# More feed-forward tiles in the gather stage of a GNN and attention layer, in three turns each

## The chip, the cores and the metric

One core of one Trainium2 chip runs the whole kernel. The metric is device time in microseconds, from launch to end; the time before is 3133.36 us, the median of three runs (3133.0 to 3136.73). The engines are named as in the profile: PE (TensorE, matmuls; PEld is its weight loads), DVE (VectorE), ACT (ScalarE), POOL (GpSimd), SP (SyncE, which here only issues transfers).

## The reference

The layer has 6250 nodes of 512 values, 100,000 edges sorted by target, and eight experts. Three branches are added and a mixture of experts follows:

```python
xn = _layernorm(x)
agg = segment_sum(xn[col], row)                      # edges: gather rows, add by node
gnn = relu(xn @ self_w.T + self_b + agg @ neigh_w.T + neigh_b)
# mix: flow attention over all nodes, then a feed-forward part
x1 = xn + flow_attention(layernorm(xn, g1, be1))     # ends with o @ Wo + bo
mix = x1 + gelu(layernorm(x1, g2, be2) @ W1 + b1) @ W2 + b2
x = x + gnn + mix
x = x + moe(layernorm(x))                            # 8 experts, the best 2 per node
```

The kernel takes xn @ neigh_w.T before the gather (it calls the result y) and starts the sums by node from xn @ self_w.T plus biases. What is gathered by edge is a row of y, 512 values (2 KB).

## The kernel before, in words

Nodes lie in 49 tiles of 128. The work goes through stages; all engines meet at the end of each. Two stages matter here.

The front stage (lines 1300 to 1526, `stages(e, FRONT, ...)`) does the attention's last products and the feed-forward part, tile by tile, for the first FRONT = 15 tiles: q scaled and turned (`turn_q`), products with the attention's matrix (`attention`), y and its statistics, y turned (`turn_y`), first products with W1, Gelu, hidden values turned, second products with W2, the sum, and a store of the tile to `xm_d`. Each product is made in split precision: ACT copies the rounded high half out of PSUM, DVE subtracts it to get the low half (`low_q`, `low_u`, `low_hidden`), and PE multiplies high by high, high by low, low by high. Beside this, POOL scatters the last 68 lists of edge records in this stage, and ACT issues loads that fill `agg`, the sums by node: AGG_FIRST large ones of AGG_SIZE = 7 tiles (1.8 MB) ahead of its first tile (L1416), the rest as single tiles, two a turn (L1449, `load_agg`). SP waits for all of them before the stage ends.

The gather stage (lines 1530 to 1829) has 139 turns of six gathers. For each, POOL fetches 128 rows of y by an indirect DMA (L1628), into buffers of two turns: turn t waits for the matmul of turn t - 2. DVE makes the turn's six one-hot tables in one operation (`hot`, L1716), one turn ahead. PE multiplies one-hot and rows (L1639, fp32, written as two records), and DVE adds the product to the tile of `agg` that the gather belongs to (`add`, L1731). The adds are in a chain: each waits for the one before.

Into these turns the remaining FUSED = 34 feed-forward tiles are woven, one tile in STEPS = 4 turns, with one PSUM bank (PM) for all of a tile's products and transposes. The place of each step is written out by hand: on PE in `spread(t, s, {j: step})`, on DVE in `turn(t, s, {j: step})`, where j says after which of the turn's six matmuls or adds the step stands. Each engine runs its own program in that order. ACT does the copies, the square root and the Gelu in the order of a tile; SP loads the next tile's rows and stores the finished one. The three turns that are left at the end hold gathers alone.

In the trace AL (L1745) is the low half of q and then of the turned y, HLf that of the hidden values; PM<-wmix is the attention, PM<-w_hi,AH the first products, PM<-w_hi,HHf the second ones.

Of the kernel before, what the change touches and what calls it, by code (L numbers as in the profile page):

```python
# [81 lines left out]
def gps_layer_kernel(nc, x, src, dst, self_wT, self_b, neigh_wT, neigh_b, Wq, bq, Wk, bk, Wv, bv, Wo, bo,  # L82
# [145 lines left out]
    with top:  # L228
# [3 lines left out]
        SCAT_TURNS = EJ // SCAT  # L232
        SCAT_A, SCAT_B, SCAT_C = 2, 18, 22
        SCAT_E, SCAT_LAST = 4, 17
        FUSED = 34
        FRONT = TILES - FUSED
        STEPS = 4
        assert FUSED * STEPS < ETILES // GRP
        assert SCAT_E * SCAT_LAST == SCAT * (SCAT_TURNS - SCAT_A - SCAT_B - SCAT_C)
        assert SCAT * SCAT_TURNS == EJ  # L240
# [1074 lines left out]
        flows = [f_slot, scat, x_in, xn_in, qs_in, xm_out, f_qs, f_tq, f_qh, f_ql, f_po, f_xnb, f_y, f_st, f_mv, f_dev, f_rs,  # L1315
                 f_tu, f_uh, f_ul, f_ph, f_hb, f_hg, f_th, f_hh, f_hl, f_pf, f_sum, f_xm]

        AGG_FIRST, AGG_SIZE, AGG_LOADS = 3, 7, 2
        AGG_REST = TILES - AGG_FIRST * AGG_SIZE
        assert AGG_REST % AGG_LOADS == 0 and AGG_REST // AGG_LOADS < FRONT  # L1320

# [250 lines left out]
        def woven(e, tile):  # L1572


            with e.Fori(0, FUSED - 1, 1) as m:
                tile(m)
            tile(FUSED - 1)

        with nc.Block() as block:

# [51 lines left out]
            @block.tensor  # L1632
            def _(e):
                def spread(t, s, steps={}):
                    e.wait_ge(f_hot.sem, f_hot.after(t))
                    for j in range(GRP):
                        e.wait_ge(g_in[j].sems[s], g_in[j].after(t, s))
                        e.wait_ge(f_add.sem, f_add.after(t - 1, j + 1))
                        e.matmul(PA[j][:, :], onehot[s][:, j, :], gathered[s][j][:, :], start=True, stop=True)\  # L1639
                            .then_inc(f_emm.sem, 1)  # L1640
                        if j in steps:
                            steps[j]()

                def turn_q(m):
                    e.wait_ge(f_qs.sem, f_qs.after(m))
                    e.wait_ge(f_xm.sem, f_xm.after(m - 1))
                    for c in range(C):
                        mm = e.transpose(PMT[:, c, :], QS[:, c * P:(c + 1) * P], ident[:, :])  # L1648
                    mm.then_inc(f_tq.sem, 1)

                def attention(m):
                    e.wait_ge(f_ql.sem, f_ql.after(m))
                    split_products(e, PM[:, :], AH, AL, wmix_hi, wmix_lo, C).then_inc(f_po.sem, 1)

                def turn_y(m):
                    e.wait_ge(f_y.sem, f_y.after(m))
                    for c in range(C):
                        mm = e.transpose(PMT[:, c, :], Y[:, c * P:(c + 1) * P], ident[:, :])
                    mm.then_inc(f_tu.sem, 1)

                def first_products(m):
                    e.wait_ge(f_ul.sem, f_ul.after(m))
                    split_products(e, PM[:, 0:HID], AH, AL, w1_hi, w1_lo, C).then_inc(f_ph.sem, 1)

                def turn_hidden(m):
                    e.wait_ge(f_hg.sem, f_hg.after(m))
                    for c in range(HC):
                        mm = e.transpose(PMT[:, c, :], HB[:, c * P:(c + 1) * P], ident[:, :])
                    mm.then_inc(f_th.sem, 1)

                def second_products(m):
                    e.wait_ge(f_hl.sem, f_hl.after(m))
                    split_products(e, PM[:, :], HH, HL, w2_hi, w2_lo, HC).then_inc(f_pf.sem, 1)

                def tile(m):
                    spread(m * STEPS, 0, {2: lambda: turn_q(m)})
                    spread(m * STEPS + 1, 1, {0: lambda: attention(m), 3: lambda: turn_y(m)})
                    spread(m * STEPS + 2, 0, {1: lambda: first_products(m), 5: lambda: turn_hidden(m)})
                    spread(m * STEPS + 3, 1, {3: lambda: second_products(m)})

                woven(e, tile)
                for t in range(FUSED * STEPS, turns):
                    spread(t, t % 2)

            @block.scalar
            def _(e):
                def tile(m):
                    e.wait_ge(f_tq.sem, f_tq.after(m))
                    e.wait_ge(f_ph.sem, f_ph.after(m - 1))
                    e.activation(AH[:, :, :], PMT[:, :, :], ACT.Copy).then_inc(f_qh.sem, 1)  # L1690
                    e.wait_ge(f_tu.sem, f_tu.after(m))
                    e.wait_ge(f_po.sem, f_po.after(m))
                    e.activation(AH[:, :, :], PMT[:, :, :], ACT.Copy).then_inc(f_uh.sem, 1)
                    e.wait_ge(f_mv.sem, f_mv.after(m))
                    e.wait_ge(f_rs.sem, f_rs.after(m - 1))
                    e.activation(sc[:, :], mv[:, 1:2], ACT.Sqrt, bias=eps_c).then_inc(f_dev.sem, 1)
                    e.wait_ge(f_hb.sem, f_hb.after(m))
                    e.activation(HB, HB, ACT.Gelu).then_inc(f_hg.sem, 1)
                    e.wait_ge(f_th.sem, f_th.after(m))
                    e.wait_ge(f_pf.sem, f_pf.after(m - 1))  # L1700
                    e.activation(HH[:, :, :], PMT[:, 0:HC, :], ACT.Copy).then_inc(f_hh.sem, 1)

                woven(e, tile)

            @block.vector
            def _(e):
# [41 lines left out]
                def low_q(m):  # L1748
                    e.wait_ge(f_ph.sem, f_ph.after(m - 1))
                    low(AL, PMT[:, :, :], AH, f_qh, f_ql, m)  # L1750
# [46 lines left out]
                def turn(t, s, steps={}, ahead=True):  # L1797
                    if ahead:
                        hot(t + 1, 1 - s)
                    values = buckets(t)  # L1800
                    for j in range(GRP):
                        add(t, j, values[j])
                        if j in steps:
                            steps[j]()

                def tile(m, last=False):
                    turn(m * STEPS, 0, {4: lambda: low_q(m)})
                    turn(m * STEPS + 1, 1, {1: lambda: y_of(m), 2: lambda: y_statistics(m), 4: lambda: sum_up(m),
                                            5: lambda: low_u(m)})
                    if last:  # L1810
                        turn(m * STEPS + 2, 0, {2: lambda: bias(m)})
                        turn(m * STEPS + 3, 1, {1: lambda: low_hidden(m), 5: lambda: mixed(m)})
                    else:
                        turn(m * STEPS + 2, 0, {2: lambda: bias(m), 4: lambda: scaled_q(m + 1)})
                        turn(m * STEPS + 3, 1, {1: lambda: low_hidden(m), 3: lambda: xn_with_bias(m + 1),
                                                5: lambda: mixed(m)})

                hot(0, 0)
                scaled_q(0)
                xn_with_bias(0)  # L1820
                with e.Fori(0, FUSED - 1, 1) as m:
                    tile(m)
                tile(FUSED - 1, last=True)
                for t in range(FUSED * STEPS, turns):
                    turn(t, t % 2, ahead=t + 1 < turns)
        Ds.close()
# [702 lines left out]
```

## Time and profile before

| | |
|---|---|
| median of three runs | 3133.36 us |
| the profiled execution | 3134.59 us |
| its span, first to last instruction | 3132.8 us |
| PE busy, DVE busy, POOL busy over the span | 2737.0, 2203.0, 2003.3 us |
| granted TensorE clock, mean | 0.926 |
| front stage | about 1209 to 1347 us |
| gather stage | about 1348 to 2437 us |

An execution takes a little longer than its span. The profile's page sums over the whole program; what a stage is limited by is read from views that are cut to its stretch. Times are counted from the span's start.

### The profile page before, as it was taken

How to read it: one execution, taken by the hardware profiler on the slowest of the kernel's cores; microseconds unless marked ns; L12 is line 12 of the kernel's file. 1: busy time of each engine (PE TensorE's matmuls, PEld its weight loads, DVE VectorE, ACT ScalarE, POOL GpSimd, SP SyncE). 2: the span in 40 equal slices, each digit the busy share in tenths (PEclk: the TensorE clock that was granted, in tenths of full speed). 3: DMA queues.
4: the chain of work that ended last, by engine and by line, in shares of the span. 5: the costliest groups of instructions: out<-in, count | busy, mean ns of one | idle time of the engine just before them, and what ended most of it. 6: DMA issues, size and time to landing. Idle time of an engine off the chain costs nothing. (4 is left out here: it accounts for less than half of the span.)

```text
span 3132.8 us, 43904 instructions
## 1 busy us (share of the span) xinstructions
PE 2737.0 (87%) x11446; PEld 1866.3 (60%) x11447; DVE 2203.0 (70%) x3541; ACT 739.1 (24%) x1253; POOL 2003.3 (64%) x2393
## 2 busy tenths in 40 slices
PE   4959999979977887979999999999998797898898
PEld 1427888854646775734444444444443695687787
DVE  9944555546646664858888888888887889566566
ACT  1003333311101113711111111111111453333333
POOL 0057777757777764657777777777776431566665
PEclk8879999999998898989999999999999556999999
DMA  3314444454655665667777777777778773676564
GB/s 108 114 31 152 153 153 152 154 182 157 230 192 187 229 203 182 206 190 240 242 237 246 235 242 238 240 238 239 242 235 198 253 256 103 223 268 214 185 204 152
DMA packets 284505, 618.95 MB, mean 198 GB/s; under 512 B 58226, under 2 KB 63355, under 8 KB 284434
## 3 DMA queue, kind: packets, MB, share of 16 engines
q0 software_dynamic: 120416, 316.67, 33.5%
q1 hardware_dynamic: 134448, 249.22, 23.4%
q10 hardware_dynamic: 29570, 52.20, 4.8%
q8 instruction: 32, 0.52, 0.1%
q14 instruction: 39, 0.32, 0.0%
HBM read 462.17 MB, written 161.39 MB: 199 GB/s over the span
## 5 line engine op out<-in xcount | busy, mean ns | idle before, releaser
L1628 POOL DMA_INDIRECT gathered<-y_d,table x834 | 811.0, 972 | 260.0 <-issue 189.9
L212 POOL DMA_INDIRECT rec_d<-rec,to x782 | 781.0, 999 | 229.8 <-issue 227.7
L1639 PE MATMUL PA<-gathered,onehot 128*128 128x512 f32 x1668 | 757.8, 596 | 27.0 <-DMA gathered<-y_d,table 25.0
L1731 DVE TENSOR_TENSOR agg<-agg,PA 128x512 f32 x834 | 570.8, 684 | 209.5 <-PE PA L1639 136.6
L1639 PEld LDWEIGHTS PA<-gathered,onehot 128*128 128x128 f32 x1668 | 305.7, 191 | 342.0 <-issue 265.4
L2469 DVE TENSOR_TENSOR ZLm<-PTZm,ZHm 128x512 fp32r<-128x512 f32 x112 | 77.5, 692 | 146.4 <-ACT ZHm L2443 146.4
L206 POOL COPY to<-place_i 128x17 int32 (+3 forms) x59 | 13.3, 226 | 228.2 <-DVE place_i L607 171.7
L2358 POOL DMA_INDIRECT ZX<-zx_d,from_m x112 | 121.6, 1085 | 29.8 <-issue 22.0
L2398 PE MATMUL PHm<-e_hi,ZHm 128*128 x448 | 136.2, 304 | 3.1 <-DVE ZLm L2469 2.5
L1716 DVE TENSOR_TENSOR onehot<-PC,row_f 128x768 f32<-128x768 f32 x139 | 132.0, 950 | 0.0
L2398 PE MATMUL PHm<-e_hi,ZLm 128*128 x448 | 126.3, 282 | 0.0
L2398 PE MATMUL PHm<-e_lo,ZHm 128*128 x448 | 126.2, 282 | 0.0
L1889 POOL TENSOR_TENSOR XMp<-XMp,b_rows 128x512 f32<-128x512 f32 x49 | 63.7, 1301 | 80.1 <-DMA XMp<-xm_d 80.1
L1126 DVE TENSOR_REDUCE dots<-QA 128x56 f32<-128x3584 f32 x28 | 108.6, 3877 | 0.1
L1111 DVE TENSOR_TENSOR SOc<-PW,bias_self 128x512 f32<-128x512 f32 x49 | 33.8, 689 | 104.5 <-PE PW L177 104.5
L1690 ACT ACTIVATE AH<-PM 128x512 fp32r<-128x512 f32 x34 | 20.3, 597 | 366.2 <-PE PM L1648 366.2
L734 DVE SCALAR_TENSOR_TENSOR V<-PB_v,r_all,bias_all 128x512 f32<-128x512 f32 x49 | 36.8, 751 | 99.2 <-PE PB_v L177 99.2
L2437 ACT ACTIVATE HBm<-HBm,w_m 128x256 f32<-128x256 f32 x112 | 57.1, 510 | 203.7 <-DVE HBm L2463 203.7
L2416 PE MATMUL PYm<-e_hi,HHm 128*128 x224 | 97.2, 434 | 8.4 <-DVE HLm L2489 4.0
L2407 PE MATMUL PTZm<-ident,ZX 128*128 128x128 f32 x448 | 71.9, 285 | 36.1 <-DMA ZX<-zx_d,from_m 35.5
L729 DVE SCALAR_TENSOR_TENSOR KT<-PB_k,r_all,bias_all 128x512 f32<-128x512 f32 x49 | 36.8, 751 | 92.3 <-PE PB_k L177 92.3
L1037 ACT ACTIVATE XHc<-PTc 128x512 fp32r<-128x512 f32 x49 | 29.2, 596 | 307.3 <-PE PTc L950 307.2
(454 smaller groups left out, 6684.4 us busy)
## 6 DMA issues: line engine op xcount, KB each, us to landing
Qc<-q_d SPq DMA_DIRECT2D x14, 1792.0 KB, 14.2
Kc<-k_d SPq DMA_DIRECT2D x14, 1792.0 KB, 11.0
gathered<-y_d,table POOLq DMA_INDIRECT x834, 3.8
xn_d<-XN SPq DMA_DIRECT2D x49, 256.0 KB, 3.2
q_d<-Q SPq DMA_DIRECT2D x49, 256.0 KB, 2.0
k_d<-K SPq DMA_DIRECT2D x49, 256.0 KB
v_d<-V SPq DMA_DIRECT2D x49, 256.0 KB, 2.0
XNc<-xn_d ACTq DMA_DIRECT2D x49, 256.0 KB
```

The lines of the kernel that those rows point to most:

```text
L212: e.indirect_dma_start(dest, bass.IndirectOffsetOnAxis(to[s][0:rows, j:j + 1], 0), rec[s][0:rows, 2 * j:2 * j + 2], None).then_inc(scat.se ...
L1126: e.tensor_reduce(dots[s][:, :, i * H:(i + 1) * H], heads(QA), AX.X, ALU.add)\
L1628: e.indirect_dma_start(gathered[t % 2][j][:, :], None, y_d, bass.IndirectOffsetOnAxis(table[:, GRP * t + j, 0:1], 0))\
L1639: e.matmul(PA[j][:, :], onehot[s][:, j, :], gathered[s][j][:, :], start=True, stop=True)\
L1716: e.tensor_tensor(onehot[s][:, :, :], PC[:, :].unsqueeze(1).broadcast_to([P, GRP, P]), row_f[:, bass.ds(GRP * t, GRP)].unsqueeze(2).broadc ...
L1731: e.tensor_tensor(rows, rows, PA[j][:, :], ALU.add).then_inc(f_add.sem, 1)
L1889: e.tensor_tensor(XM[s][:, :], XM[s][:, :], b2_rows[:, :], ALU.add).then_inc(f_xb.sem, 1)
L2358: e.indirect_dma_start(ZX[s][:, :], None, table, bass.IndirectOffsetOnAxis(from_m[:, s:s + 1], 0))\
L2398: mm = e.matmul(PH[s % 2][:, 0:HID], a[:, s % 2, c, :], b[:, bass.ds(n, 1), c, :].rearrange("p e n -> p (e n)"), start=(c == 0 and i == 0) ...
L2407: mm = e.transpose(PTZ[s % 2][:, c, :], ZX[s][:, c * P:(c + 1) * P], ident[:, :])
L2416: mm = e.matmul(PY[s % 2][:, :], a[:, s % 2, m, :], b[:, bass.ds(n, 1), m, :].rearrange("p e n -> p (e n)"), start=(m == 0 and i == 0), st ...
L2469: e.tensor_tensor(ZL[:, s % 2, :, :], PTZ[s % 2][:, :, :], ZH[:, s % 2, :, :].bitcast(F32), ALU.subtract).then_inc(f_zl.sem, 1)
```

## The change

FUSED goes from 34 to 44, so FRONT from 15 to 5, and STEPS from 4 to 3: 44 tiles take 132 turns, and seven turns of gathers alone follow. All places of the steps on PE and DVE are new. With an odd number of turns a tile begins on buffer 0 or 1 in turn, so the loops run over two tiles (`odd`). AGG_FIRST goes from 3 to 7: all 49 tiles of `agg` are loaded by seven large transfers that ACT issues ahead of its first tile, and no single loads are left.

```diff
-        FUSED = 34
+        FUSED = 44
         FRONT = TILES - FUSED
-        STEPS = 4
+        STEPS = 3
...
-        AGG_FIRST, AGG_SIZE, AGG_LOADS = 3, 7, 2
+        AGG_FIRST, AGG_SIZE, AGG_LOADS = 7, 7, 2
...
         def woven(e, tile):
-            with e.Fori(0, FUSED - 1, 1) as m:
-                tile(m)
-            tile(FUSED - 1)
+            with e.Fori(0, FUSED - 3, 2) as m:
+                tile(m, 0)
+                tile(m + 1, 1)
+            tile(FUSED - 2, 0)
+            tile(FUSED - 1, 1)
...
             # PE
-                def tile(m):
-                    spread(m * STEPS, 0, {2: lambda: turn_q(m)})
-                    spread(m * STEPS + 1, 1, {0: lambda: attention(m), 3: lambda: turn_y(m)})
-                    spread(m * STEPS + 2, 0, {1: lambda: first_products(m), 5: lambda: turn_hidden(m)})
-                    spread(m * STEPS + 3, 1, {3: lambda: second_products(m)})
+                def tile(m, odd):
+                    spread(m * STEPS, odd, {1: lambda: turn_q(m), 3: lambda: attention(m)})
+                    spread(m * STEPS + 1, 1 - odd, {0: lambda: turn_y(m), 3: lambda: first_products(m)})
+                    spread(m * STEPS + 2, odd, {0: lambda: turn_hidden(m), 3: lambda: second_products(m)})
...
             # DVE
-                def tile(m, last=False):
-                    turn(m * STEPS, 0, {4: lambda: low_q(m)})
-                    turn(m * STEPS + 1, 1, {1: lambda: y_of(m), 2: lambda: y_statistics(m), 4: lambda: sum_up(m),
-                                            5: lambda: low_u(m)})
...
-                        turn(m * STEPS + 2, 0, {2: lambda: bias(m), 4: lambda: scaled_q(m + 1)})
-                        turn(m * STEPS + 3, 1, {1: lambda: low_hidden(m), 3: lambda: xn_with_bias(m + 1),
-                                                5: lambda: mixed(m)})
+                def tile(m, odd, last=False):
+                    turn(m * STEPS, odd, {2: lambda: low_q(m), 4: lambda: y_of(m), 5: lambda: y_statistics(m)})
+                    turn(m * STEPS + 1, 1 - odd, {0: lambda: sum_up(m), 2: lambda: low_u(m), 4: lambda: bias(m),
+                                                  5: lambda: None if last else scaled_q(m + 1)})
+                    turn(m * STEPS + 2, odd, {1: lambda: low_hidden(m),
+                                              2: lambda: None if last else xn_with_bias(m + 1), 5: lambda: mixed(m)})
```

## Rows read from the trace of the kernel before

**Rows 1.** Sums by stretch: length, busy us by engine, granted clock, DMA share, GB/s.

```profile
1370.00:2420.00 1050.00, 957.12 (x2982) 492.56 (x2980) 852.94 (x1392) 164.45 (x237) 798.88 (x822) 1.00 0.78 237
...
1399.50:1403.00 3.50, 3.18 (x6) 1.87 (x7) 0.69 (x1) 0.00 (x0) 2.59 (x4) 0.51 0.77 247
```

**Rows 2.** The page's costliest groups: POOL's gathers, busy, mean ns, idle before.

```profile
L1628 POOL DMA_INDIRECT gathered<-y_d,table x834 | 811.0, 972 | 260.0 <-issue 189.9
```

**Rows 3.** Waits from 1456 to 2376 us: total us, times, longest us.

```profile
DVE agg L1731 <- PE PA L1639: 100.1, 150, 1.8
...
PE PM L177 <- DVE AL L1745: 50.5, 60, 0.9
...
PE PM L177 <- DVE HLf L1745: 27.6, 30, 0.9
```

**Rows 4.** Timeline of PE over one tile: start, length, instruction, idle before, releaser.

```profile
1709.07 0.50 PE L177 MATMUL PM<-wmix_hi,AH 128*128 128x512 f32 x1 [0.94 <-DVE AL L1745]
...
1711.98 2.73 PE L1639 MATMUL PA<-gathered,onehot 128*128 128x512 f32 x6
...
1719.34 0.39 PE L177 MATMUL PM<-w_hi,AH 128*128 128x256 f32 x1 [0.75 <-DVE AL L1745]
...
1720.82 3.60 PE L1639 MATMUL PA<-gathered,onehot 128*128 128x512 f32 x8
...
1728.98 0.50 PE L177 MATMUL PM<-w_hi,HHf 128*128 128x512 f32 x1 [0.92 <-DVE HLf L1745]
...
1730.48 4.45 PE L1639 MATMUL PA<-gathered,onehot 128*128 128x512 f32 x10
...
1739.75 0.50 PE L177 MATMUL PM<-wmix_hi,AH 128*128 128x512 f32 x1 [0.94 <-DVE AL L1745]
```

**Rows 5.** The gather matmuls' line, turns 0 to 132: duration, first and last start.

```profile
L1639 PE MATMUL PA<-gathered,onehot x1585: 589/593/1217, 1358.0 to 2376.7; 128*128 128x512 f32 x199
```

**Rows 6.** Timeline of DVE over the same tile.

```profile
1703.09 0.95 DVE L1716 TENSOR_TENSOR onehot<-PC,row_f 128x768 f32<-128x768 f32 x1
1703.96 0.68 DVE L1731 TENSOR_TENSOR agg<-agg,PA 128x512 f32 x1
...
1713.15 0.69 DVE L1731 TENSOR_TENSOR agg<-agg,PA 128x512 f32 x1 [1.84 <-PE PA L1639]
...
1714.35 0.68 DVE L1731 TENSOR_TENSOR agg<-agg,PA 128x512 f32 x1
...
1715.88 0.69 DVE L1731 TENSOR_TENSOR agg<-agg,PA 128x512 f32 x1
1716.79 0.69 DVE L1731 TENSOR_TENSOR agg<-agg,PA 128x512 f32 x1 [0.23 <-DVE agg L1731]
...
1718.60 0.68 DVE L1745 TENSOR_TENSOR AL<-PM,AH 128x512 fp32r<-128x512 f32 x1
...
1721.98 0.69 DVE L1731 TENSOR_TENSOR agg<-agg,PA 128x512 f32 x1 [0.32 <-PE PA L1639]
...
1723.18 0.68 DVE L1731 TENSOR_TENSOR agg<-agg,PA 128x512 f32 x1
...
1727.90 0.69 DVE L1731 TENSOR_TENSOR agg<-agg,PA 128x512 f32 x1 [0.23 <-DVE agg L1731]
1728.51 0.42 DVE L1745 TENSOR_TENSOR HLf<-PM,HHf 128x256 fp32r<-128x256 f32 x1
```

**Rows 7.** Timeline of PE near the gather stage's begin: its longest pause there.

```profile
1399.82 1.22 PE L1639 MATMUL PA<-gathered,onehot 128*128 128x512 f32 x1 [2.50 <-DMA gathered<-y_d,table]
```

**Rows 8.** The line that ends the front stage: duration ns, first and last start.

```profile
L1325 POOLq EVENT_SEMAPHORE  x2: 17/17/17, 1347.0 to 1347.1; - x2
...
L1325 POOLq DRAIN  x1: 5601/5601/5601, 1313.4 to 1313.4; - x1
```

**Rows 9.** Timeline of ACT in the front stage: issue of loads behind three large ones.

```profile
1219.70 8.59 ACTq L1449 DMA_DIRECT2D agg<-self_d  x2
```

**Rows 10.** Timeline of SP in the front stage: the first tile's store.

```profile
1249.28 0.36 SPq L1348 DMA_DIRECT2D xm_d<-XMe  x1
```

More of the change, by code:

```diff
@@ L1686, in _, with tile @@
             def _(e):
-                def tile(m):
+                def tile(m, odd):
                     e.wait_ge(f_tq.sem, f_tq.after(m))
@@ L1804, in turn @@
                             steps[j]()
-                def tile(m, last=False):
-                    turn(m * STEPS, 0, {4: lambda: low_q(m)})
-                    turn(m * STEPS + 1, 1, {1: lambda: y_of(m), 2: lambda: y_statistics(m), 4: lambda: sum_up(m),
-                                            5: lambda: low_u(m)})
[L1810 to L1813, printed above, removed]
-                        turn(m * STEPS + 2, 0, {2: lambda: bias(m), 4: lambda: scaled_q(m + 1)})
-                        turn(m * STEPS + 3, 1, {1: lambda: low_hidden(m), 3: lambda: xn_with_bias(m + 1),
-                                                5: lambda: mixed(m)})
+                def tile(m, odd, last=False):
[4 more added lines that the diff above has]
+                                              2: lambda: None if last else xn_with_bias(m + 1), 5: lambda: mixed(m)})
                 hot(0, 0)
@@ L1820, in _ @@
                 xn_with_bias(0)
-                with e.Fori(0, FUSED - 1, 1) as m:
-                    tile(m)
-                tile(FUSED - 1, last=True)
+                with e.Fori(0, FUSED - 3, 2) as m:
+                    tile(m, 0)
+                    tile(m + 1, 1)
+                tile(FUSED - 2, 0)
+                tile(FUSED - 1, 1, last=True)
                 for t in range(FUSED * STEPS, turns):
```

## The prediction, made before the changed kernel ran

> **What bounds the kernel now.** I read the page's slices first, to find the stage that the change rewrites. It is the gather stage (834 row gathers, one PE matmul and one DVE add each), from about 1348 us to 2437 us; the front stage stands before it, from 1209 us. Then I took the sums over the gather stage. There PE is busy 957 of 1050 us at the full clock, DVE 853 and POOL 799 [rows 1]. The three are near one another, so a busy share doesn't say which sets the pace, and I went on to the waits. POOL never stands longer than its own 0.31 us between two gathers: 811.0 busy and 260.0 idle over 834 make 1.28 us each [rows 2]. PE waits for one thing alone, and three times a tile: 60 waits for AL and 30 for HLf in 30 tiles, none over 0.9 us; DVE in turn waits for PE's gather matmuls [rows 3]. So PE and DVE pace each other. A low half (AL, HLf) is made by DVE only after it has come through the adds that stand before it in its program; PE's products wait for the low half, and DVE's next add waits for the gather matmul behind those products.
>
> The timeline of one tile shows this as three legs, from the start of one product group to that of the next: attention 1709.07, first products 1719.34, second products 1728.98, and the next attention at 1739.75 [rows 4]. They are 10.27, 9.64 and 10.77 us, 30.68 us for a tile of four turns. The first 33 tiles took 1358.0 to 2376.7 [rows 5], 1018.7 us: 33 x 30.68 = 1012.4, and 6.3 us of starting up.
>
> **The gather stage.** A tile keeps all its own work and stands in three turns instead of four: six gathers, matmuls and adds and one hot table fewer to hide it. There are 44 tiles instead of 34 (132 woven turns instead of 136). The new places of the steps decide what DVE has to run through in each leg, so I build the three legs again from pieces of the old one.
>
> The pieces on PE [rows 4]: attention to the matmul behind it 2.91 (1709.07 to 1711.98), first products 1.48 (1719.34 to 1720.82), second 1.50 (1728.98 to 1730.48). From that matmul's start to its add on DVE 1.17 (1711.98 to 1713.15 in [rows 6]). The pieces on DVE [rows 6]: add, another operation, add 1.20 (1713.15 to 1714.35); root and bias between two adds also 1.20 (1721.98 to 1723.18); add and statistics to the next operation 1.53 (1714.35 to 1715.88); add to add 0.91 (1715.88 to 1716.79); hot table to add 0.87; add to a low half 0.61 (1727.90 to 1728.51). From a low half's start to PE's products 0.74 (AL, 1718.60 to 1719.34) or 0.47 (HLf, 1728.51 to 1728.98).
>
> Leg 1, attention to first products. The attention now stands behind matmul 3 of the first turn, so DVE's add 4 comes after it; then y, add 5, statistics, hot, add 0, sum, add 1, add 2, low_u: 2.91 + 1.17 + 1.20 + 1.53 + 0.87 + 1.20 + 0.91 + 0.61 + 0.74 = 11.14. Leg 2, first to second products: add 4, root and bias, add 5, scaled q, hot, add 0, add 1, low hidden: 1.48 + 1.17 + 1.20 + 1.20 + 0.87 + 0.91 + 0.61 + 0.47 = 7.91. Leg 3, second products to the next attention: add 4, add 5, the mixed sum, hot, add 0, add 1, add 2, low_q: 1.50 + 1.17 + 0.91 + 1.20 + 0.87 + 1.82 + 0.61 + 0.74 = 8.82. A tile takes 27.87 us.
>
> What PE itself has to do is less. A gather matmul is two records 0.43 apart (eight records span 3.60, the last one 0.59 [rows 4, 5]), 0.86 each. In leg 1 PE has 2.91 + 6 x 0.86 and four transposes (0.44, an estimate: each has a quarter of such a record's columns), 8.5 us, and waits 2.6 us; the like sums give waits of about 0.7 in leg 2 and 1.7 in leg 3. The whole of PE's own work is 18 x 0.86 + 5.89 + 1.1 = 22.5 us a tile. Of the ten tiles added none is hidden, since the new legs are not filled by POOL (18 x 1.28 = 23.1 us a tile) nor by PE. ACT's copies and Gelu and SP's loads for the next tile lie beside DVE's stretches, so I charge nothing for them: in leg 2 PE may stand for the Gelu ahead of the hidden transposes, since bias begins only behind add 4, but DVE still has four operations before the low half by then. If that cover were gone, the Gelu's and the copy's lengths (under 1 us together) would come on the leg. One price is open: hot to add behind the statistics, 0.87 here, which could be as long as one more operation (0.60) or 0; over 44 tiles that is 0 to 26 us, and I keep 0.87, from the only row of that kind.
>
> **The clock.** In the old woven stretch no wait is over 0.9 us and the clock is whole (1.00 over 1370 to 2420) [rows 1, 3]. The one pause of 2.50 us ends at 1399.82 [rows 7], and the granted clock is 0.51, the lower of its two levels (1.2 GHz), from 1399.5 to 1403.0 [rows 1], before it is back at 2.4 GHz. Leg 1's pause of 2.6 us (2.5 by the profile's modelled ends) is of that length and returns with every tile. PE comes back at half rate for up to 3.2 us, which loses up to 1.6 us, and the first products and the matmul behind them (1.48 + 0.86) take it on leg 2's path. The bounds are 0 and 1.6 a tile; I take 1.0, on the upper side, since the pause equals the row's. So 28.87 us a tile.
>
> The Trainium skill, "TensorE: Matmul & The Clock Gate", section "HAM oscillation — how this bites in real kernels", has groups of matmuls each start at the lower clock again, when the wait between them is long enough. By that rule each tile would pay the whole price, and it speaks against this change; the trace agrees at its one long pause.
>
> Woven part after: 44 x 28.87 + 6.3 = 1276.6 us against 1018.7, so +257.9. Behind turn 132 both kernels run out on the last 42 gathers; there the old one still has a tile (turns 132 to 135), the new one has none. I leave that end as it is, give or take 4 us.
>
> **The front stage.** Ten of 15 tiles leave it. What is then late is POOL: its last scatter of records has landed at 1313.4 and its drain lasts 5.60 us, to 1319.0; the stage ended at 1347.0 [rows 8]. So 28.0 us go, if the five tiles and the seven loads are done by 1319. The loads are 49 tiles of 256 KB as before, 12.8 MB, but all issued by ACT ahead of its first tile. After three of them ACT already stood: the two issues that follow take 8.59 us from 1219.70 [rows 9]. Four more are 7.3 MB; at 237 GB/s [rows 1] that holds ACT for 31 us, to about 1251. The first store came 21.0 us after ACT's release (1249.28 [rows 10] against 1228.29); a tile took at most (1347.0 - 1249.28) / 14 = 7.0. So the fifth tile is stored by about 1251 + 21 + 28 = 1300. It stays under POOL with some 19 us to spare; without that cover the 28 us shrink by what is over.
>
> **Sum.** The profiled execution took 3134.59 us (span 3132.8): 3134.6 + 257.9 - 28.0 = 3364.5. The median of the runs is 1.2 us lower than that execution, so 3363.
>
> **Rivals.**
> 1. The clock stays whole, because the pause comes out a little shorter: 44 x 27.87 + 6.3 = 1232.6, which gives 3319. For it: one row alone shows the drop. Against it: the pause is as long. Chance 0.28.
> 2. The waits keep their old size, and a tile only loses a turn's six matmuls: 30.68 - 5.15 = 25.53; 44 x 25.53 + 6.3 - 1018.7 = +110.9, so 3216. For it: three waits a tile are what there is now. Against it: DVE's stretch in leg 1 has lost only adds that PE also lost. Chance 0.09.
> 3. The other side: DVE's low halves are ready when PE comes, and POOL's issue sets the pace, 23.1 us a tile: 44 x 23.1 + 6.3 - 1018.7 = +4, and with the front 3110. It decides as soon as a tile takes less than 23.65 us ((1018.7 + 28.0 - 6.3) / 44). For it: PE's own 22.5 us and POOL's 23.1 both leave room. Against it: DVE's order would have to be broken, as each low half stands behind two or three adds whose matmuls end just before. Chance 0.08.
> 4. The loads hold ACT beyond 1319 and the front stage gives nothing back: 3364 + 28 = 3391. Against it the 19 us to spare. Chance 0.05.
> 5. Every tile pays the full 1.6 us of half clock: 44 x 29.47 + 6.3 gives +284.3, and 3390 in all. It is the upper end of the forecast, and I count its 0.15 apart.
>
> **How the numbers follow.** The forecast, 3363, holds 0.35 by itself, with 3340 to 3380. Rivals 1, 4 and 5 lie within 3280 to 3415 (the low end is rival 1 with the pieces 0.9 us a tile shorter, the high end rival 5 with hot's open price); these together are 0.83. Less than 0.2% (6 us), which is about what the measurement can tell from no change, would need a tile of 23.5 to 23.8 us, between rival 3 and all others: 0.02. Faster is rival 3 and a rest, 0.09; slower 0.89.
>
> **What would show it.** In the changed kernel's timeline the attention should begin about every 28 to 29 us; PE should wait for AL twice a tile, about 2.6 us before the first products and 1.7 before the attention, and under 1 us for HLf; POOL should wait for PE. The granted clock over the woven stretch should fall under 1.00, in short pieces behind the longer AL wait. POOL's drain should end the front stage near 1319. The prediction is wrong if PE's waits for AL stay near 0.9 us, or if PE waits for gathers. It is off in one term if the clock stays at 1.00.

## The result, and the profile after

The changed kernel takes 3375.13 us (median of four runs, 3372.63 to 3380.81), the kernel before, timed beside it, 3133.18 (3132.2 to 3136.73). The ratio is 1.0775, with a 95% interval of 1.0762 to 1.0789. It is slower, by 242 us, and 12 us slower than forecast. The profiled execution took 3375.62 us (span 3373.9, mean granted clock 0.911).

The rows of after follow in the order of the rows of before. First the sums by stretch, with the columns of [rows 1]: the woven stretch, and one stretch of half clock.

```profile
1340.00:2560.00 1220.00, 1003.95 (x3142) 526.69 (x3142) 833.80 (x1405) 199.88 (x289) 720.41 (x746) 0.96 0.64 196
1931.30:1934.70 3.40, 3.40 (x13) 2.70 (x13) 0.15 (x1) 0.00 (x0) 0.00 (x0) 0.50 0.44 146
```

Against [rows 1] every engine is less busy: PE 82% instead of 91%, DVE 68% instead of 81%, POOL 59% instead of 76%, and the clock is 0.96 instead of 1.00. All engines got idler at once, so none of them sets the pace by its own work. The page's group of POOL's gathers and the waits from 1456 to 2376 us (total, times, longest) say the same, and answer [rows 2, 3]:

```profile
L1630 POOL DMA_INDIRECT gathered<-y_d,table x834 | 805.0, 965 | 542.9 <-PE PA L1641 381.3
```

```profile
POOL gathered L1630 <- PE PA L1641: 273.5, 224, 4.5
...
DVE agg L1732 <- PE PA L1641: 270.8, 228, 3.8
...
PE PM L177 <- DVE AL L1746: 146.8, 63, 3.4
...
PE PM L177 <- DVE HLf L1746: 15.4, 31, 0.7
```

POOL now stands for PE (542.9 us idle instead of 260.0). PE's waits for AL have grown from 50.5 to 146.8 us at the same count of two a tile, and the longest from 0.9 to 3.4.

The timeline of PE over one tile answers [rows 4]:

```profile
1918.87 0.50 PE L177 MATMUL PM<-wmix_hi,AH 128*128 128x512 f32 x1 [1.52 <-DVE AL L1746]
...
1921.78 2.74 PE L1641 MATMUL PA<-gathered,onehot 128*128 128x512 f32 x6
...
1930.90 0.39 PE L177 MATMUL PM<-w_hi,AH 128*128 128x256 f32 x1 [3.37 <-DVE AL L1746]
...
1933.34 3.42 PE L1641 MATMUL PA<-gathered,onehot 128*128 128x512 f32 x6
...
1937.24 2.74 PE L1641 MATMUL PA<-gathered,onehot 128*128 128x512 f32 x6
1940.42 0.51 PE L177 MATMUL PM<-w_hi,HHf 128*128 128x512 f32 x1 [0.44 <-DVE HLf L1746]
...
1949.43 0.51 PE L177 MATMUL PM<-wmix_hi,AH 128*128 128x512 f32 x1 [1.62 <-DVE AL L1746]
```

The legs of this tile are 12.03, 9.52 and 9.01 us. The first products run in the half-clock stretch shown above, and the six records of gathers behind them begin in it: the products take 2.44 us to the first gather, and the six records 3.42, where six take 2.74 at the full clock (the other two such lines). Counted from the same view over all tiles, leg 1 has a mean of 11.71 (11.72 with the first tile). Leg 2 is 7.87 in the 16 tiles without half clock and 9.41 in the 28 with it, and leg 3 is 8.89. From attention to attention a tile takes 29.51 us (43 intervals).

Up to turn 132 the gather matmuls run from 1321.0 to 2619.2, 1298.3 us against 1018.7 in [rows 5]:

```profile
L1641 PE MATMUL PA<-gathered,onehot x1585: 590/592/1214, 1321.0 to 2619.2; 128*128 128x512 f32 x199
```

The front stage ends when POOL's drain ends, as [rows 8] answered for before; then ACT's issue of the large loads and SP's first and fifth store, which answer [rows 9, 10]:

```profile
L1325 POOLq EVENT_SEMAPHORE  x2: 17/17/17, 1309.9 to 1310.0; - x2
...
L1325 POOLq DRAIN  x1: 5601/5601/5601, 1304.2 to 1304.2; - x1
```

```profile
1211.95 24.90 ACTq L1416 DMA_DIRECT2D agg<-self_d  x5
1236.96 0.60 ACT L1433 ACTIVATE QH<-PTQ 128x512 fp32r<-128x512 f32 x1 [24.92 <-issue]
```

```profile
1264.48 0.34 SPq L1348 DMA_DIRECT2D xm_d<-XMe  x1
...
1285.67 0.33 SPq L1348 DMA_DIRECT2D xm_d<-XMe  x1
```

The budget of the two profiles, +241.1 us of span, is: the gathers up to turn 132 +279.6; the front stage, from its first load to its end, 102.6 us instead of 135.6, so -32.9; from turn 132 to the last add -2.1; the stages ahead -4.2; and less than a microsecond besides. The stages ahead are the same instructions in all thirteen profiles of this study, and the front stage's first load is issued anywhere between 1207.3 and 1213.1. That isn't all scatter: the nine kernels with five tiles in front lie at 1207.3 to 1210.4, the four with fifteen at 1211.2 to 1213.1. Why the same instructions end some 3 us sooner is open.

### The profile page after: what moved, and what is told of

It reads as the page before. It is cut to its first block and busy times, and to the rows that moved or that the text cites. A ratio compares the mean times of both kernels' runs of the same rounds, so it can differ in the third digit from the quotient of the medians.

```text
span 3373.9 us, 43621 instructions
## 1 busy us (share of the span) xinstructions
PE 2797.0 (83%) x11446; PEld 1879.0 (56%) x11447; DVE 2195.1 (65%) x3541; ACT 733.5 (22%) x1248; POOL 1993.5 (59%) x2393
## 5 line engine op out<-in xcount | busy, mean ns | idle before, releaser
L1630 POOL DMA_INDIRECT gathered<-y_d,table x834 | 805.0, 965 | 542.9 <-PE PA L1641 381.3
L1641 PE MATMUL PA<-gathered,onehot 128*128 128x512 f32 x1668 | 799.7, 616 | 50.1 <-DMA gathered<-y_d,table 47.8
L1641 PEld LDWEIGHTS PA<-gathered,onehot 128*128 128x128 f32 x1668 | 316.3, 200 | 359.5 <-issue 302.8
L177 PE MATMUL PM<-w_hi,AH 128*128 128x256 f32 x176 | 59.6, 339 | 134.3 <-DVE AL L1746 134.3
L177 PEld LDWEIGHTS PM<-w_hi,AH 128*128 128x128 f32 x176 | 37.9, 216 | 170.8 <-DVE AL L1746 170.8
L177 PE MATMUL PM<-wmix_hi,AH 128*128 128x512 f32 x176 | 74.3, 422 | 67.5 <-DVE AL L1746 67.5
L1691 ACT ACTIVATE AH<-PM 128x512 fp32r<-128x512 f32 x44 | 26.3, 597 | 401.8 <-PE PM L1650 401.8
L1694 ACT ACTIVATE AH<-PM 128x512 fp32r<-128x512 f32 x44 | 26.3, 597 | 383.9 <-PE PM L1660 383.9
L2435 ACT ACTIVATE HBm<-HBm,w_m 128x256 f32<-128x256 f32 x112 | 57.1, 510 | 203.9 <-DVE HBm L2461 203.9
```

Source lines behind the costliest of these rows:

```text
L177: last = eng.matmul(bank, a[:, c, :], b[:, c, :], start=(c == 0 and a is hi and b is whi), stop=(c == n - 1 and a is lo))
L1630: e.indirect_dma_start(gathered[t % 2][j][:, :], None, y_d, bass.IndirectOffsetOnAxis(table[:, GRP * t + j, 0:1], 0))\
```

## The experiments

The kernel before was timed anew with each group of experiments (3133.15, 3127.89 and 3127.59 us), so kernels of different groups are compared by their ratios to it. Tiles and legs are counted as above.

### The three-turn weave with 34 tiles

```diff
-        FUSED = 44
+        FUSED = 34
-        AGG_FIRST, AGG_SIZE, AGG_LOADS = 7, 7, 2
+        AGG_FIRST, AGG_SIZE, AGG_LOADS = 3, 7, 2
```

> The weave of three turns a tile alone: 34 tiles woven and 15 in front as before, loads as before. Theory (the chain from step to step sets 29.51 us a tile, measured in the changed kernel, whatever the number of tiles): 34 tiles take 102 turns in 34 x 29.51 = 1003.3 us, the 30 turns up to turn 132 run plain at 7.55 us each = 226.5, together 1229.8 against 1018.7 before, so about 3133 + 211 = 3344 us (3335 to 3355), with some 20 to 24 stretches of half clock. Rival (the ten additional tiles are the cost, not their pace): within 20 us of before, 3133 to 3153.

Measured 3345.05 us, ratio 1.0679 (1.0659 to 1.0699), in the theory's band. The legs are 11.71, 7.85 or 9.45, and 8.96, with half clock in 22 of 34 tiles, so the pace of a tile is that of the changed kernel. It is the pace, not the number of tiles, that costs: with ten tiles fewer in the gathers, and the front stage long again, only some 30 us are saved. The waits from 1456 to 2336 us:

```profile
PE PM L177 <- DVE AL L1746: 140.5, 60, 3.5
PE PM L177 <- DVE HLf L1746: 15.0, 30, 0.7
```

### The low halves one add earlier

```diff
-  turn(m * STEPS, odd, {2: lambda: low_q(m), 4: lambda: y_of(m), 5: lambda: y_statistics(m)})
-  turn(m * STEPS + 1, 1 - odd, {0: lambda: sum_up(m), 2: lambda: low_u(m), 4: lambda: bias(m),
+  turn(m * STEPS, odd, {1: lambda: low_q(m), 4: lambda: y_of(m), 5: lambda: y_statistics(m)})
+  turn(m * STEPS + 1, 1 - odd, {0: lambda: sum_up(m), 1: lambda: low_u(m), 4: lambda: bias(m),
...
-  turn(m * STEPS + 2, odd, {1: lambda: low_hidden(m),
+  turn(m * STEPS + 2, odd, {0: lambda: low_hidden(m),
```

> The changed kernel with the three subtractions that make a low half each placed one add earlier in DVE's order. Theory (each leg is a chain of DVE instructions in which an add of about 0.9 us stands ahead of the step that the products wait for): the legs 11.71, 7.87 and 8.89 lose up to 0.91 each, less where ScalarE's copy then becomes the last to come; TensorE's pause before the first products shrinks from 2.8 to about 1.9 and the half clock (0.98 us a tile) goes with it: about 26 us a tile and 3375 - 44 x 3.5 = 3221 us; 3265 if the half clock stays. Rival (the copies on ScalarE, not the order on DVE, set the legs): 3375 within 10.

Measured 3275.92 us, ratio 1.0461 (1.0444 to 1.0479), 98 us under the changed kernel by the ratios. The legs became 10.80, 6.98 (without half clock) and 8.20, that is 0.91, 0.89 and 0.69 shorter: an add taken out of DVE's stretch comes off the leg, and the rival falls. The expectation that the clock recovers with the shorter pause fell too. The stretches of half clock rose from 28 to 35, although the pause before the first products is now 1.85 or 2.45 us. The line of PE that ends the pause, and the sums over the stretch that follows:

```profile
1802.06 0.38 PE L177 MATMUL PM<-w_hi,AH 128*128 128x256 f32 x1 [1.85 <-DVE AL L1746]
```

```profile
1803.20:1806.60 3.40, 3.40 (x9) 1.85 (x8) 1.04 (x3) 0.00 (x0) 0.60 (x1) 0.50 0.51 175
```

### The statistics one add earlier

```diff
-  turn(m * STEPS, odd, {2: lambda: low_q(m), 4: lambda: y_of(m), 5: lambda: y_statistics(m)})
+  turn(m * STEPS, odd, {2: lambda: low_q(m), 4: lambda: (y_of(m), y_statistics(m))})
```

> The changed kernel with the statistics of y one add earlier, so that an add, not the aggregate of the statistics, stands ahead of the next comparison with the row numbers (hot). The same instructions lie in the same leg. Theory (the load of the six bucket numbers starts only behind the aggregate's wait, and its 0.82 or 1.41 us come late for the next add): the leg attention to first products loses the 0.57 us by which it exceeded the forecast, 44 x 0.57 = 25 us, 3350 (3340 to 3355); if the shorter pause also keeps the clock whole, 43 more, 3307. Rival (the comparison costs that behind any instruction): 3375 within 5.

This and the next but one test the step of the forecast that was off, so first the rows of the changed kernel that raised the question. DVE's timeline in the tile shown above, and DVE's load of the six bucket numbers there:

```profile
1925.48 0.18 DVE L1773 BATCH_NORM_AGGREGATE mv_f<-stats_f 128x2 f32<-128x6 f32 x1
...
1925.70 0.96 DVE L1717 TENSOR_TENSOR onehot<-PC,row_f 128x768 f32<-128x768 f32 x1
1927.45 0.69 DVE L1732 TENSOR_TENSOR agg<-agg,PA 128x512 f32 x1 [0.79 <-PE PA L1641]
```

```profile
L1722 DVEq TENSOR_LOAD <-bucket_of_tile x1: 1412/1412/1412, 1925.8 to 1925.8; - x1
```

From hot to add are 1.75 us, where the forecast put 0.87. The profile names PE as the releaser, but PE's matmul had long been done: it is the last of the six records that start at 1921.78 and end at 1924.52. What the add waits for is its address. DVE's sequencer begins the load of the numbers at 1925.8, after hot (1925.70), which itself stood behind the aggregate's wait, and the load takes 1.41 us. In the tile before it took 0.82 and hot to add 1.15. The load is the short one in even turns (counted from 0) and the long one in odd turns, so with three turns a tile the two alternate from tile to tile.

Measured 3352.38 us, ratio 1.0702 (1.0685 to 1.072), 23 us under the changed kernel by the ratios. The size is as expected, its parts are not. Leg 1 is 11.52, only 0.19 shorter instead of 0.57, which is 8 us; most of the rest is the clock, with half clock in 23 tiles instead of 28. Two tiles' rows show why:

```profile
1892.00 0.95 DVE L1717 TENSOR_TENSOR onehot<-PC,row_f 128x768 f32<-128x768 f32 x1
1892.86 0.68 DVE L1732 TENSOR_TENSOR agg<-agg,PA 128x512 f32 x1
...
1919.98 0.95 DVE L1717 TENSOR_TENSOR onehot<-PC,row_f 128x768 f32<-128x768 f32 x1
1921.37 0.69 DVE L1732 TENSOR_TENSOR agg<-agg,PA 128x512 f32 x1 [0.43 <-issue]
```

With an add ahead of hot the load begins 0.27 us before hot instead of 0.10 behind it. The short load is then covered (0.86), the long one is not (1.39). So the load is late here too, and the experiment did not take the whole price away.

### One gather's matmul three times in the pause

```diff
-  e.matmul(PA[j][:, :], onehot[s][:, j, :], gathered[s][j][:, :], start=True, stop=True)\
-      .then_inc(f_emm.sem, 1)
+  for _ in range(3 if j in again else 1):
+      mm = e.matmul(PA[j][:, :], onehot[s][:, j, :], gathered[s][j][:, :], start=True, stop=True)
+  mm.then_inc(f_emm.sem, 1)
...
-  spread(m * STEPS + 1, 1 - odd, {0: lambda: turn_y(m), 3: lambda: first_products(m)})
+  spread(m * STEPS + 1, 1 - odd, {0: lambda: turn_y(m), 3: lambda: first_products(m)}, (3,))
```

> The changed kernel with one gather's matmul in TensorE's pause before the first products given three times in place of once (the same product into the same bank), so that some 1.7 of the 2.8 us of waiting are filled and DVE's adds wait for nothing new. Theory (the 28 stretches of half clock come from this pause and cost 1.54 us each, 0.98 us a tile): the stretches in the gathers go, 28 x 1.54 = 43 us, 3332 (3325 to 3345). Rival A (the stretches have another cause, or cost nothing at the end): 28 stretches stay, 3375 within 5. Rival B (TensorE's own work sets the end): 44 x 1.7 = 75 us more, 3450.

Measured 3332.74 us, ratio 1.0642 (1.0624 to 1.0659), 42 us under the changed kernel, with more work on PE. There is no stretch of half clock left in the woven part, leg 2 is 7.89 in all tiles, and legs 1 and 3 are unchanged (11.72 and 8.90). The waits from 1456 to 2376 us and the sums from 1456 to 2256:

```profile
PE PM L177 <- DVE AL L1747: 95.3, 65, 1.7
```

```profile
1456.00:2256.00 800.00, 699.53 (x2242) 359.66 (x2240) 565.39 (x954) 135.96 (x196) 486.79 (x505) 1.00 0.66 202
```

Filling the pause before the first products takes the half clock away, and the half clock costs 28 x 1.54 = 43 us. Both rivals fall.

### The bucket numbers a turn early

```diff
+  early = []
...
-  values = buckets(t)
+  values = early.pop() if early else buckets(t)
...
-  turn(m * STEPS, odd, {2: lambda: low_q(m), 4: lambda: y_of(m), 5: lambda: y_statistics(m)})
+  turn(m * STEPS, odd, {2: lambda: low_q(m), 3: lambda: early.append(buckets(m * STEPS + 1)),
+                        4: lambda: y_of(m), 5: lambda: y_statistics(m)})
```

> The changed kernel with the six bucket numbers of a tile's second turn loaded in its first turn, behind the fourth add, where DVE waits two us for TensorE anyway; the statistics stay where they are. Theory (all of the 0.57 us by which the leg attention to first products exceeded the forecast is the load of the numbers behind the aggregate): from hot to add 0.87 in every tile, the leg 11.1, 44 x 0.57 = 25 us, 3350 (3343 to 3356) if the share of half clock stays; the clock alone can move this by up to 43 more, as its stretches did not get fewer where the pause was 1.85 us. Rival (the aggregate itself delays the comparison): the leg stays 11.7, 3375 within 5.

Measured 3324.69 us, ratio 1.0629 (1.0611 to 1.0646), 46 us under the changed kernel by the ratios. Hot to add is 0.87 in all 34 tiles counted, and leg 1 has a mean of 11.14, the forecast's sum to the hundredth:

```profile
1936.22 0.18 DVE L1773 BATCH_NORM_AGGREGATE mv_f<-stats_f 128x2 f32<-128x6 f32 x1
...
1936.43 0.96 DVE L1717 TENSOR_TENSOR onehot<-PC,row_f 128x768 f32<-128x768 f32 x1
1937.30 0.68 DVE L1732 TENSOR_TENSOR agg<-agg,PA 128x512 f32 x1
```

The statistics stand where they stood, so the aggregate itself delays nothing, and the late load is the whole of the 0.57. That is 25 us; most of the other 21 come from the clock, which falls in 16 tiles instead of 28.

### Other places for the steps

```diff
-  spread(m * STEPS, odd, {1: lambda: turn_q(m), 3: lambda: attention(m)})
-  spread(m * STEPS + 1, 1 - odd, {0: lambda: turn_y(m), 3: lambda: first_products(m)})
-  spread(m * STEPS + 2, odd, {0: lambda: turn_hidden(m), 3: lambda: second_products(m)})
+  spread(m * STEPS, odd, {1: lambda: turn_q(m), 5: lambda: attention(m)})
+  spread(m * STEPS + 1, 1 - odd, {1: lambda: turn_y(m), 5: lambda: first_products(m)})
+  spread(m * STEPS + 2, odd, {2: lambda: turn_hidden(m), 5: lambda: second_products(m)})
...
-  turn(m * STEPS, odd, {2: lambda: low_q(m), 4: lambda: y_of(m), 5: lambda: y_statistics(m)})
-  turn(m * STEPS + 1, 1 - odd, {0: lambda: sum_up(m), 2: lambda: low_u(m), 4: lambda: bias(m),
-                                5: lambda: None if last else scaled_q(m + 1)})
-  turn(m * STEPS + 2, odd, {1: lambda: low_hidden(m),
-                            2: lambda: None if last else xn_with_bias(m + 1), 5: lambda: mixed(m)})
+  turn(m * STEPS, odd, {0: lambda: low_q(m), 5: lambda: y_of(m)})
+  turn(m * STEPS + 1, 1 - odd, {0: lambda: y_statistics(m), 1: lambda: low_u(m), 4: lambda: bias(m),
+                                5: lambda: None if last else xn_with_bias(m + 1)})
+  turn(m * STEPS + 2, odd, {0: lambda: low_hidden(m), 1: lambda: sum_up(m),
+                            2: lambda: None if last else scaled_q(m + 1), 3: lambda: mixed(m)})
```

> The changed kernel with the same 44 tiles in three turns, but other places: TensorE's products behind the sixth gather of their turn rather than the fourth, the transposes behind the second, second and third; on DVE the low halves behind the first, second and first add, the statistics off the leg from attention to the first products, the sum and the scaling in the third turn. Theory (the legs, not the number of instructions, made the three-turn tile long; with some six gathers of room between DVE's step and TensorE's the software queue's pace decides, 3 x 7.68 = 23.05 us a tile as before): the 132 turns take about 1014 to 1020 us again, the front stage keeps its 33 us, so 3133 - 33 = 3100 (3090 to 3110), no half clock in the gathers. Rival (three turns do not hold a tile's chain through one bank of PSUM at all): at least 26 us a tile, 3375 - 44 x 3.5 = 3221 or more.

Measured 3092.04 us, ratio 0.9884 (0.9868 to 0.9901): faster than both kernels, with the same instructions as the changed one. A tile takes 23.04 us. The timeline of PE over one tile, without waits in front of the products; POOL's group on the page; and its waits from 1456 to 2336 us:

```profile
1814.15 0.50 PE L177 MATMUL PM<-wmix_hi,AH 128*128 128x512 f32 x1
...
1822.61 0.62 PE L177 MATMUL PM<-w_hi,AH 128*128 128x256 f32 x1
...
1829.33 0.80 PE L177 MATMUL PM<-w_hi,HHf 128*128 128x512 f32 x1
...
1836.87 0.51 PE L177 MATMUL PM<-wmix_hi,AH 128*128 128x512 f32 x1
```

```profile
L1630 POOL DMA_INDIRECT gathered<-y_d,table x834 | 809.8, 971 | 260.2 <-issue 171.9
```

```profile
POOL gathered L1630 <- issue: 141.4, 464, 0.3
...
POOL gathered L1630 <- PE PA L1641: 68.9, 226, 0.3
```

POOL is back at [rows 2] (811.0 busy and 260.0 idle there), with no wait over 0.3 us. So a tile's whole chain does fit into three turns through one bank. What it needed is room between the transposes and the products they feed (four, four and three gathers, instead of two, three and three), and DVE's steps early in that room.

The expectation of no half clock was missed: three stretches of 3.4 us are left in the woven part, from 1768.0, 1996.7 and 2136.7, each at a pause of PE of 2.2 to 2.7 us in front of a gather's matmul. The first of them:

```profile
1767.06 1.13 PE L1641 MATMUL PA<-gathered,onehot 128*128 128x512 f32 x2 [2.69 <-DMA gathered<-y_d,table]
```

### PE's half and DVE's half alone

First PE's three lines of the faster version, with DVE's as in the changed kernel:

```diff
-  spread(m * STEPS, odd, {1: lambda: turn_q(m), 3: lambda: attention(m)})
+  spread(m * STEPS, odd, {1: lambda: turn_q(m), 5: lambda: attention(m)})
...
```

> TensorE's half of the faster version alone: the changed kernel with the products behind the sixth gather of their turn and the transposes behind the second, second and third; DVE's order as in the changed kernel. Theory (the room between DVE's step and TensorE's is what counts, from whichever side it is opened): DVE's fifth add no longer stands behind attention, which takes one gather and one add, 1.2 + 0.6 us, out of the leg to the first products (11.7 to about 9.9); the other two legs come near what TensorE itself needs for them (six gathers 5.15, products 1.4, transposes 0.2 to 0.4, so 6.8 and 7.0 to 7.6): about 24.3 a tile, 25.3 with the half clock, 3375 - 44 x 4.2 to 5.2 = 3146 to 3190. Rival (TensorE's places alone make the faster version): 3092 within 8.

Measured 3163.63 us, ratio 1.0119 (1.0102 to 1.0135). Legs 10.18, 6.45 (8.12 in nine tiles with half clock) and 7.78, 24.77 a tile. Of its 44 pauses before the first products 21 are about 1.8 us long, and the nine drops follow nine of these. Two of the 21, and the sums over what follows, with a drop and without (granted clock 0.51 and 1.00):

```profile
1493.01 0.38 PE L177 MATMUL PM<-w_hi,AH 128*128 128x256 f32 x1 [1.81 <-DVE AL L1746]
...
1543.07 0.39 PE L177 MATMUL PM<-w_hi,AH 128*128 128x256 f32 x1 [1.81 <-DVE AL L1746]
```

```profile
1493.90:1497.30 3.40, 3.40 (x10) 2.09 (x9) 2.66 (x6) 0.42 (x1) 0.41 (x2) 0.51 0.53 165
1543.00:1546.40 3.40, 3.33 (x17) 2.37 (x18) 2.96 (x7) 0.42 (x1) 1.51 (x2) 1.00 0.74 243
```

Then DVE's lines, with PE's as in the changed kernel:

```diff
-  turn(m * STEPS, odd, {2: lambda: low_q(m), 4: lambda: y_of(m), 5: lambda: y_statistics(m)})
+  turn(m * STEPS, odd, {0: lambda: low_q(m), 5: lambda: y_of(m)})
...
```

> DVE's half of the faster version alone: the changed kernel with DVE's order of that version, TensorE's places as in the changed kernel. Theory: the low halves come one or two adds earlier and the statistics leave the leg to the first products, which takes 0.9 + 0.6 us of DVE and the late numbers out of it, but y now waits for one add more behind attention; about 24.5 to 26 a tile, 3375 - 44 x 3.5 to 5 = 3155 to 3220. Rival A (DVE's order alone makes the faster version): 3092 within 8. Rival B (y's later place costs what the rest gives): 3375 within 15.

Measured 3174.2 us, ratio 1.0153 (1.0136 to 1.017). Legs 9.99, 6.98 and 8.04, 25.02 a tile, no half clock. Both times lie in their theories' ranges, and the rivals fall. Each half alone gives some 200 us of the 284 that the two profiles differ by, and neither reaches POOL's pace. Both sides of the handover open the same room, and only together do they open enough in leg 1, which with either half is still 1.4 to 1.6 us longer than the 8.59 of the faster version.

### The faster version with 34 tiles

Both sides' places are those of the faster version.

```diff
-        FUSED = 44
+        FUSED = 34
-        AGG_FIRST, AGG_SIZE, AGG_LOADS = 7, 7, 2
+        AGG_FIRST, AGG_SIZE, AGG_LOADS = 3, 7, 2
```

> The faster version with 34 tiles woven, 15 in front and the loads of before. Theory (with the room in the legs three turns a tile go at the software queue's pace, so that the weave itself gains and loses nothing, and the faster version's whole gain over the kernel before is the front stage that ends 33 us earlier with five tiles): the kernel before within 0.3%, ratio 0.997 to 1.003. Rival (the three-turn weave is itself quicker, and the ten tiles add nothing): ratio about 0.989.

Measured 3122.02 us, ratio 0.9979 (0.997 to 0.9989). It lies in the theory's band, though the interval leaves out 1: the weave itself is worth some 0.2%. In the profiles the gathers take 1008.8 us to turn 132 instead of 1018.7, but 63.4 us from there to the last add instead of 57.1. Most of the faster version's 1.2% is the front stage.

### The loads alone, and the loads taken back

The kernel before with seven large loads, and none inside the front stage:

```diff
-        AGG_FIRST, AGG_SIZE, AGG_LOADS = 3, 7, 2
+        AGG_FIRST, AGG_SIZE, AGG_LOADS = 7, 7, 2
-                    if not (isinstance(t, int) and t >= AGG_REST // AGG_LOADS):
+                    if AGG_REST and not (isinstance(t, int) and t >= AGG_REST // AGG_LOADS):
```

> The kernel before with the seven large loads at the front stage's begin and no loads of the aggregate inside the stage; 34 tiles, 15 in front, four turns. Theory (ScalarE issues the loads and can't copy until they are issued, about 18 us for the four more by the changed kernel's trace, and with 15 tiles the tiles, not the software queue, end the stage): the stage ends 8 to 18 us later, 3141 to 3151. Rival (other engines wait for the weights and for the first inputs until then anyway, or the 28 issues taken out of the stage give it back): 3133 within 4.

Measured 3147.13 us, ratio 1.0057 (1.0041 to 1.0074), 13 to 23 us slower, at the upper end of the theory's band. ACT's timeline, the drain's line and SP's first store:

```profile
1216.13 25.09 ACTq L1416 DMA_DIRECT2D agg<-self_d  x5
1241.33 0.60 ACT L1433 ACTIVATE QH<-PTQ 128x512 fp32r<-128x512 f32 x1 [25.11 <-issue]
```

```profile
L1325 POOLq EVENT_SEMAPHORE  x2: 17/17/17, 1366.8 to 1366.9; - x2
...
L1325 POOLq DRAIN  x1: 5601/5601/5601, 1314.0 to 1314.0; - x1
```

```profile
1269.07 0.36 SPq L1348 DMA_DIRECT2D xm_d<-XMe  x1
```

With 15 tiles POOL is done at 1319.6 but the stage ends at 1366.8, 19.8 later than in [rows 8], and the first store is 19.8 later than in [rows 10]. The loads' cost is real where the tiles end the stage. In the changed kernel it should be hidden, and the next kernel, the changed one with three large loads and the other rows spread over its first four tiles, tests that:

```diff
-        AGG_FIRST, AGG_SIZE, AGG_LOADS = 7, 7, 2
+        AGG_FIRST, AGG_SIZE, AGG_LOADS = 3, 7, 7
```

> The changed kernel with three large loads at the front stage's begin and the other 28 rows of the aggregate loaded in its first four tiles, seven each; 44 tiles in three turns. Theory (with five tiles in front the software queue's scatter and its drain end the stage, and the loads have some 20 us to spare beneath it): 3375 within 4. Rival (ScalarE's issue of the loads ends the stage): 3375 - 12 to 18 = 3357 to 3363.

Measured 3373.16 us, ratio 1.0784 (1.0766 to 1.0802) against the changed kernel's 1.0775: no difference. POOL's drain ends the front stage in both (102.7 and 102.6 us from its first load), so the second part of the change does nothing in this kernel.

## Why the prediction was right, and where its terms were off

The forecast, 3363 us, is 0.4% under the time, and its mechanism held: the new places of the steps, not POOL or PE, set the length of a tile, PE pauses longest before the first products, and the clock pays for that pause. PE's pauses came out at 3.05, 0.48 and 1.53 us in the mean, where the text put 2.6, 0.7 and 1.7. (Its own pieces give 1.05 for the second, 7.91 less 1.48 + 5.16 + 0.22, but no later term uses it.)

| term | forecast | measured | effect on the sum, us |
|---|---|---|---|
| leg 1 | 11.14 | 11.71 | +25.1 |
| leg 2 without half clock, leg 3 | 7.91, 8.82 | 7.87, 8.89 | +1.3 |
| half clock, mean over the tiles | 1.0 | 28 x 1.54 / 44 = 0.98 | -0.9 |
| start-up of the woven part | 6.3 | 1298.3 - 44 x 29.51 = -0.1 | -6.3 |
| front stage | -28.0 | -32.9 | -4.9 |
| behind turn 132 | 0 | -2.1 | -2.1 |
| stages ahead of the front | 0 | -4.2 | -4.2 |

The effects sum to +8.0. The mean of the 43 intervals, 29.51, is 0.06 above the sum of the mean legs, which gives 2.6 more; 3364.5 + 10.6 = 3375.1, against 3375.62 for the profiled execution.

**The mis-sized step is hot to add in leg 1.** The text called it the open price, with 0 to 26 us, and kept 0.87 "from the only row of that kind". It measured 1.15 and 1.75 in turns, 1.46 in the mean, so nearly all of the 26 us came. The bucket numbers loaded early gave the 0.87 back and leg 1 with it. The row was not the only one: over 124 such places in the trace of before, from 1390 to 2340 us, hot to add is 0.86 in 62 and has a mean of 1.14 in the other 62, those where the load took its longer form. A look at all of them would have shown that something other than hot stands there, and that its cover gets thinner where hot comes right behind a wait.

**The clock.** The average price, 1.0 us, was close (0.98), and filling the pause showed where it comes from. That it was close is partly luck: the reason given, that the pause has the row's length and returns with every tile, is only half true. In 16 of 44 tiles the pause brings no drop, and with pauses of 1.85 and 2.45 us there were 35 drops. Inside one kernel length does count. The late load makes the pauses alternate between two lengths from tile to tile. In the changed kernel the drop comes in 16 of the 22 tiles with the longer pause (mostly 3.4 us) and in 12 of the 22 with the shorter (mostly 2.8); with the statistics earlier, in 20 of 22 (3.1) and 3 of 22 (2.6). The Trainium skill, "TensorE: Matmul & The Clock Gate", section "HAM oscillation — how this bites in real kernels", has every group of matmuls start slow behind a wait that is long enough. That no drop is left once the pause is filled agrees with it; 28 of 44 here and 16 of 44 with the numbers early do not, and the measurement decides.

**The front stage.** The -28 us came as -33, since POOL's scatter itself ended 5 us sooner. That is so in all nine kernels with five tiles in front (102.0 to 103.5 us from the first load to the drain's end). What in the ten tiles slowed it was not tested. ACT was released at 1236.9, not about 1251: the rate of a later stage was too low for these loads, whose last five issues took 24.9 us. The fifth store began at 1285.7, not 1300, so POOL covered it with 24 us instead of 19, and taking the loads back moved nothing, as the forecast's sum had it.

**The rivals.** The clock staying whole (3319) fell; with the pause filled, the kernel shows that price, 3333, 14 above the rival's: leg 1 is 0.57 longer, the front stage and the start-up shorter. Waits of the old size (3216) fell with 146.8 us of waits for AL. The loads holding the front (3391) fell with the loads taken back. Full price in every tile (3390) fell at 28 of 44. POOL setting the pace, the rival on the other side, did not happen, but its price was sound: with the steps moved a tile takes 23.04 us, against the 23.1 it named. Its objection, that DVE's order would have to be broken, was only half of it, as PE's places alone give 200 us.

## What to carry to other kernels

Where two engines hand work to and fro in program order, price a tighter weave by its legs: everything that the slower side has to run through between two handovers, rather than the sum of the work. Then move the consumer away from the producer on its own queue until the legs are filled, before giving up on the weave; here the same instructions went from 7.8% slower to 1.2% faster than the old kernel. A gain counts only if it leaves the engine that sets the stage's pace: the ten tiles paid through the front stage they left, not in the gathers.

## What the runs showed of the hardware

- DVE's load of six numbers into registers takes 0.81 us in even turns and 1.41 in odd ones, in all thirteen profiles. Only in the first turn of a tile, with DVE's new order, it is often longer, up to 2.37 us. It runs beside DVE's work, but not past a wait that stands ahead of it in the program; the next add with such an address waits for it. The time between two adds then hides or shows it: in a tile's second turn 0.87, 1.15, 1.39 or 1.75 us from hot to add, in the changed kernel and with the statistics or the numbers earlier.
- From kernel to kernel the number of half-clock stretches (each 3.4 us long) does not follow the mean pause before the first products: none in 44 tiles at 0.42 us (DVE's order alone), none at 1.34 (filled), 9 at 1.50 (PE's places alone), 35 at 2.13 (low halves earlier), 16 at 2.48 (numbers early), 23 at 2.86 (statistics earlier), 28 at 3.05 (the changed kernel). The 35 came in a kernel whose tile, 27.24 us, is nearly the 27.3 us between most of its stretches. Inside a kernel the longer pauses are hit more often, yet of 21 pauses of 1.8 us nine were hit and twelve not. What picks the tiles is open.
- ACT did nothing else while it issued large loads: in the changed kernel, behind three loads of 1.8 MB, each further one kept it for 4.6 to 7.6 us. Where the tiles end the stage, as with the loads alone, the stage ended 19.8 us later.
